# Attention: two value sums and two placings gathered into one group at every fourth unit

### What is the reference?

```python
# layer 0 (q = k = v)
qh = q.reshape(HEADS, b, s, hd)
scores = jnp.einsum('hbqd,hbkd->hbqk', qh, kh) * scale
attn = jax.nn.softmax(scores, axis=-1)
out = jnp.einsum('hbqk,hbkd->hbqd', attn, vh)
# layer 3, over blocks of 128 keys
s_blk = jnp.einsum('bhqd,bhkd->bhqk', q, k_blk) * scale
m = jnp.max(s_blk, axis=-1, keepdims=True)
e = jnp.exp(s_blk - m)
num = num + jnp.einsum('bhqk,bhkd->bhqd', e, v_blk)
den = den + jnp.sum(e, axis=-1, keepdims=True)
```

### What was edited?

Two sums (`o`) now stand together in units 3 and 7, with one placing ahead of them and one behind them. The list has a new entry, `put`, for ScalarE's copy of the placed rows, apart from `place`, TensorE's products: the copy of the second placing of a group stands one unit later than its products, behind the next exponential. `out`, `add` and the turn's neighbours move by one unit or so.

```diff
             for i in range(AHEAD):
                 ahead(i)
                 if 8 <= i < 12:
-                    order.append(("place", 0, i - 8))
+                    order += [("place", 0, i - 8), ("put", 0, i - 8)]
             if kind == 0:
                 order.append(("values", 0, 0))
             for i in range(128):
                 t, u = i // 8, i % 8
-                if kind == 0 and t > 4 and t % 4 == 1 and u in (0, 2):
-                    order.append(("add" if u == 0 else "finish", t // 4 - 1, 0))
+                if kind == 0 and t > 4 and t % 4 == 1 and u in (1, 2):
+                    order.append(("add" if u == 1 else "finish", t // 4 - 1, 0))
                 if i % 32 in (8, 14, 20, 26) and i // 32 + 1 < 4:
                     order.append(("keys", i // 32 + 1, (i % 32 - 8) // 6))
                 order.append(("b", t, u))
                 ahead(i + AHEAD)
-                if u in (0, 2) and t > 0:
-                    order.append(("o", t - 1, 2 + u // 2))
-                if u % 2 == 1 and t + 1 < 16:
-                    order.append(("place", t + 1, u // 2))
-                if kind == 0 and t >= 4 and t % 4 == 0 and u in (5, 7):
-                    order.append(("turn" if u == 5 else "out", t // 4 - 1, 0))
-                if u in (4, 6):
-                    order.append(("o", t, u // 2 - 2))
+
+                if u in (3, 7):
+                    if t + 1 < 16:
+                        order.append(("place", t + 1, u // 2 - 1))
+                        order.append(("put", t + 1, u // 2 - 1))
+                    if u == 7 or t > 0:
+                        for k in range(2):
+                            order.append(("o", t, k) if u == 7 else ("o", t - 1, 2 + k))
+                    if t + 1 < 16:
+                        order.append(("place", t + 1, u // 2))
+                if u in (0, 4) and (u == 4 or t > 0) and t + u // 4 < 16:
+                    order.append(("put", t + u // 4, 3 - u // 2))
+                if kind == 0 and t > 4 and t % 4 == 1 and u == 0:
+                    order.append(("out", t // 4 - 1, 0))
+                if kind == 0 and t >= 4 and t % 4 == 0 and u == 5:
+                    order.append(("turn", t // 4 - 1, 0))
                 if u == 6 and t + 1 < 16 and kind == 0:
                     order.append(("values", t + 1, 0))
             order += [("o", 15, 2), ("o", 15, 3)]
@@ act: the walk through the list
                 for s, i, u in order:
-                    if s == "place":
+                    if s == "put":
                         put(i, u)
```

### Where does the old version spend its time?

One profiled execution on the slowest core, in us unless ns is written; L12 is line 12 of the kernel. 1 busy time (PEld: TensorE's weight loads), 2 busy tenths in 40 slices (PEclk: granted clock), 3 DMA queues, 4 the chain that ended last, 5 costly groups with the idle time before them and its releaser, 6 DMA issues.

```text
span 1928.3 us, 25621 instructions
## 1 busy us (share of the span) xinstructions
PE 1572.3 (82%) x9076; PEld 1064.5 (55%) x9076; DVE 1259.4 (65%) x2947; ACT 1029.5 (53%) x1832; POOL 596.9 (31%) x593
## 2 busy tenths in 40 slices
PE   4997599998799699839989976985893799995694
PEld 3776133333577488527879865985792222223693
DVE  5687478884688633563435946694783688864583
ACT  2553177787455355344537633763571388882372
POOL 3674100001377400252026637564105000002303
PEclk9999589999799799869989987996896699997797
DMA  4110803300221200210000010002561722300472
GB/s 147 60 52 19 147 12 50 50 1 1 65 76 38 66 1 1 62 45 1 1 1 11 1 44 1 1 1 73 146 183 43 168 38 40 50 1 13 131 221 87
DMA packets 113703, 103.64 MB, mean 54 GB/s; under 512 B 17655, under 2 KB 98631, under 8 KB 113353
## 3 DMA queue, kind: packets, MB, share of 16 engines
q1 hardware_dynamic: 110734, 97.02, 20.7%
q0 software_dynamic: 2048, 4.20, 0.7%
q10 hardware_dynamic: 792, 0.79, 0.2%
HBM read 88.21 MB, written 13.76 MB: 53 GB/s over the span
## 4 chain that ended last, share of the span: by engine, by line
PE 49%; DVE 27%; POOL 8%; ACT 5%; issue 5%; DMA 3%; another core or an unknown queue 1%; POOLq 1%; SPq 0%; DVEq 0%; ACTq 0%
PE bank L93 9%; PE bank L95 8%; PE bank L94 8%; PE bank L2325 5%; PE bank L2340 5%; DVE x L1494 5%; PE bank L2295 4%; DVE mx L2510 4%; DVE xn L240 2%; PE bank L2302 2%; DVE st L201 2%; DVE q L709 1%; POOL yg L1991 1%; PE bank L955 1%
## 5 line engine op out<-in xcount | busy, mean ns | idle before, releaser
L2510 DVE TENSOR_REDUCE mx<-bank 128x1 f32<-128x512 f32 (+1 forms) x512 | 323.7, 681 | 76.3 <-PE bank L2295 73.6
L2440 ACT ACTIVATE e<-bank 128x512 f32<-128x512 f32 x512 | 276.7, 596 | 63.6 <-PE bank L2325 60.6
L2325 PE MATMUL bank<-qq,kk 99*128 99x512 bf16 (+1 forms) x512 | 161.6, 396 | 2.3 <-ACT e L2440 1.8
L2577 POOL TENSOR_TENSOR osb<-ot,rc 128x128 f32<-128x128 f32 x32 | 12.9, 405 | 451.7 <-DVE rc L2535 451.7
L1510 POOL TENSOR_TENSOR midl<-mid,midh 128x512 fp32r<-128x512 f32 (+1 forms) x96 | 126.0, 1320 | 77.8 <-ACT midh L1430 77.7
L1035 DVE TENSOR_TENSOR hl<-q,hh 128x512 fp32r<-128x512 f32 x64 | 49.1, 767 | 130.9 <-ACT hh L1005 108.9
L184 PE MATMUL bank<-cf,xn 128*128 128x128 f32 x192 | 42.2, 361 | 100.1 <-DVE xn L240 75.6
L93 PE MATMUL bank<-wdh,midh 128*128 128x256 f32 (+1 forms) x384 | 113.2, 295 | 9.8 <-DVE x L1494 9.7
L218 POOL TENSOR_SCALAR rs<-mv 128x4 f32<-128x4 f32 x48 | 11.8, 245 | 348.0 <-DVE mv L205 347.2
L94 PE MATMUL bank<-wdl,midh 128*128 128x256 f32 (+1 forms) x384 | 110.9, 289 | 0.0
L95 PE MATMUL bank<-wdh,midl 128*128 128x256 f32 (+1 forms) x384 | 110.7, 288 | 0.0
(11 more groups left out here) (399 smaller groups left out, 4626.4 us busy)
## 6 DMA issues: line engine op xcount, KB each, us to landing
w<-in_L_ffn_W SPq DMA_DIRECT2D x30, 512.0 KB
w<-in_L_ffn_W SPq DMA_DIRECT2D x30, 256.0 KB
qq<-scratch SPq DMA_DIRECT2D x19, 384.0 KB
w<-in_L_ffn_w_kernel SPq DMA_DIRECT2D x16, 344.0 KB
w<-in_L_ffn_w_kernel SPq DMA_DIRECT2D x16, 320.0 KB
wo<-in_L_ffn_wo_kernel SPq DMA_DIRECT2D x16, 320.0 KB
w<-in_L_ffn_W SPq DMA_DIRECT2D x30, 128.0 KB
sorted_y<-y SPq DMA_DIRECT2D x30, 128.0 KB, 1.8
```

Source lines behind the costliest of these rows:

```text
L2325: e.matmul(b_bank(t, u, j), keys(kk[0:K], t, b)[:, k * 128:(k + 1) * 128], queries(qq[0:K], t, b), start=True, stop=True).then_inc(*at_b.t ...
L2440: e.activation(er[u][:, j * 512:(j + 1) * 512], b_bank(t, u, j), ACT.Exp, bias=0.0, scale=scale).then_inc(*at_e.tick(n, t, u, j))
L2510: e.tensor_reduce(mxa[t % 3][:, o:o + nkb], bank[place_a["a", t, u, j]].rearrange("p (k n) -> p k n", k=nkb), X, ALU.max).then_inc(*at_max ...
```

### What were the times without the change?

| What | Value |
|---|---|
| Time, median of 3 | 1922.06 us (1920.04 to 1922.88) |
| Profiled execution | 1930.14 us, its span 1928.3 us |
| Busy over the span | PE 82%, DVE 65%, ACT 53%, POOL 31% |
| First attention, 270 to 300 us | PE 29.68, DVE 27.08, ACT 25.50 us busy; PE clock 1.00 |
| Second attention, 1550 to 1580 us | PE 29.14, DVE 26.60, ACT 24.73 us busy; PE clock 1.00 |
| Tiles in 290 to 410 us | 8 (its copies of the values on ACT) |
| Tiles in 1560 to 1680 us | 9 (its transposes on DVE) |

### What did the forecast say?

TensorE set the pace before; behind the group, starved VectorE would stretch a second-attention tile by 0.7 us to 14.0. Losses of 11 us there and 6 us in the first attention gave 1938 us, range 1912 to 1962.

### What happened to the run time?

Slower: a run takes 2.8% more time than it did.

The change made the kernel slower: 1977.47 us median (1969.96 to 1990.56, 10 runs) against 1926.17 us (1920.04 to 1929.1, 10 runs), a ratio of 1.0276 with a 95% interval of 1.0251 to 1.0302. That is 51.3 us, where 16 us had been forecast, and above the range of 1912 to 1962 us.

A forecast was written before the change was run, and what follows sets the result against it.

The forecast's parts named there:

- VectorE starves behind the group: Second attention: VectorE has work for about 1.4 us at the group's start, next product after 3.1 us, so starves for 1.7.
- TensorE sets the pace before the change: Second attention's steady part, 13.3 us a tile: TensorE busy 29.1 of 30 us, VectorE 26.6, ScalarE 24.7.
- Fewer switches between wide and narrow products free TensorE by 0.3 to 0.7 us in four units: On TensorE, eight entries or exits of narrow products per four units, some 0.1 us each, become two to five.
- The other half of a tile, without the split, 6.5 to 6.7 us: Second attention: the group can start again only 6.5 to 6.7 us later; ScalarE asks the same.
- The first attention would lose half as much as the second, 6 us: First attention, about 14.9 us a tile before, more work on TensorE: loses 6 us against 11 in the second.

### Why was the prediction wrong?

The direction was right, and so was the first half of the mechanism, that VectorE starves behind the group; the size was a third of what it is: 16 us forecast, 51.3 us measured. The main cause of the measured loss is the length of the group: over two sums and two placings VectorE and ScalarE run dry, cannot catch up, and then hold TensorE back. With one of the two sums taken out of each group the kernel took 1925.05 us against 1977.47, the time of before. With each of VectorE's reduces reading half of its columns, the grouped order with the second copy moved ahead of the next exponential gained 49 us (1957.04 to 1908.38) and the old order 13 us (to 1911.46). What the forecast missed is what TensorE's waits then do to its clock, the full size of the loss in the first attention, and the place of the second copy.

**TensorE sets the pace before the change: right.** Halving what VectorE's reduces read in the old order shortened a tile only from 13.3 to 12.95 us; 0.3 us of it is the wait for the split.

**Fewer switches between wide and narrow products free TensorE by 0.3 to 0.7 us in four units: right, by an estimate.** The group took 2.26 us where 2.25 had been summed, and no switch between sums and placings can be seen inside it. By an estimate from the rows (the group, eight pairs of 512-column products at 0.44 us, 0.1 us for the way in) TensorE needs 5.9 us for four units, where the old order needs 6.5 (half of the 12.95 us tile of the old order with half reduces, in which it never waits). The Trainium skill, "TensorEngine Tiling (Array Packing)", section "Key Properties", says that changing the tiling mode drains the engine. The trace fits that at the group's borders, about 0.1 us each, and shows no such cost between a sum and a placing.

**VectorE starves behind the group: right, with its size.** Forecast was an idle time of 1.7 us in the half tile in which VectorE also splits the maxima; the trace shows 1.72 us. This half was put at 7.4 us and took 7.56.

**The other half of a tile, without the split, 6.5 to 6.7 us: too small.** It took 6.84 us. I had counted the exponentials and the copies as a sum of work and not looked where in ScalarE's queue the second copy stands: between two exponentials, right after ScalarE has sat idle. With the copy moved ahead of the exponential this half took 6.58 us, within the forecast, and the tile 14.13 us instead of 14.40. The forecast had 14.0. Over the whole kernel the moved copy was worth 20 us (1957.04 us), as the falls of the clock in the second attention went with it.

**The clock was not in the sum: the step that failed.** I took the granted clock of 1.00 over into the new order and put nothing for a change of it. In the new order TensorE waits in each half tile, and in the second attention five of twelve steady tiles ran a group at about 1.2 GHz (granted 0.53 over 3.5 us in one of them), 1.65 us each, 8.3 us in all; in the first attention the granted clock of the steady part fell from 0.99 to 0.94. The tile just before one such fall had TensorE busy 12.66 of 14.41 us. With 168 repeated products put where TensorE waits, none of these tiles was left in the second attention (13.78 of 14.51 us busy), and the kernel took 1967.61 us in spite of them. The Trainium skill, "TensorE: Matmul & The Clock Gate", section "A second HAM failure mode: psum-queue depth-cycling", tells of a kernel whose short idle times between groups, from cycling through banks, make the clock go back and forth between its two levels. The trace here agrees: the waits are for banks, and they are short. Over the steady part of the second attention TensorE's products waited 21.0 us (15.2 us ahead of stage b's, which ScalarE's exponentials release, and 5.8 us ahead of stage a's), none longer than 0.64 us by the profile; before the change they waited 3.4 us in all.

**The first attention would lose half as much as the second, 6 us: wrong.** It lost 24.8 us. Its shortest tiles went from 13.50 to 14.57 us, nearly as far as those of the second attention (13.3 to 14.40). Here too VectorE holds them in the main: in the grouped order with the copy moved ahead they took 14.08 us, and 12.94 us once VectorE's reduces read half. The mean of 14.9 us that I argued from came from a few long tiles (15.0 to 18.7 us; the longest three hold the outputs), and says nothing on the others.

**The ramps were not in the sum.** At the start of both attentions the clock is still at half, and the first transpose came 4.3 and 4.6 us later after stage b began. The sums of a tile come later in the grouped order, and the mean clock of the ramps was 0.62 and 0.65 instead of 0.70 and 0.72. How these 9 us divide between the two was not tried, so their cause is open.

In terms of the span: steady tiles at full clock 1.1 us longer, 24 of them, 26 us, where the forecast had 0.7 us in one attention and half of it in the other; falls of the clock 8.3 us in the second attention, and in the first about 7 us, an estimate, as it is only what is left of its 19.7 us; ramps 9 us.

### What carries over to other kernels?

When work is gathered into one block on the pacing engine, compare its length with the work that the banks can hold for the engines behind it (here 1.4 us of reduces against 3.1 us without a new product), and the idle time that comes of it with the slack of those engines. Before the change VectorE was busy 11.8 of 13.3 us a tile, so some 1.5 us a tile were free. With one sum in the group it was idle 1.6 us a tile (11.5 of 13.08 us busy) and nothing was lost, though it ran dry for 0.98 us behind a group; with two sums it was idle 2.85 us (11.56 of 14.41) and the tile grew. If the pacing engine will then wait, add to the sum that its clock may fall, and look at where in each queue a moved copy stands: in an idle time, or right behind it.

### What did the runs show of the hardware?

Giving TensorE more to do made the kernel faster: 168 repeated products in its waits took it from 1977.47 to 1967.61 us, as the granted clock in the steady part of the second attention stayed at 1.00 instead of 0.95 and that of the first rose from 0.94 to 0.99. The falls came without any long pause: no product in the steady part of the second attention waited longer than 0.64 us, and no weight load longer than about 1.1 us. With one half tile 0.26 us shorter (the moved copy) they were gone in the second attention, though not in the first, where the clock was granted at 0.96 in the mean. Which waits bring a fall stays open: with the moved copy TensorE was busy 12.87 of 14.14 us a tile and no tile fell; with two sums together and the placings outside the group it was busy 12.9 of 14.24 us, and four of twelve tiles fell.
